# Softmax of the 64-wide attentions: per-head exponentials on ScalarE, scores laid out head by head

### Which function is being tuned?

```python
def _L1_xattn_ref(hidden_states, encoder_hidden_states, Wq, Wk, Wv, Wo, bo):
    ...
    scores = jnp.einsum('bhsd,bhkd->bhsk', q, k) * scale
    probs = jax.nn.softmax(scores, axis=-1)
    out = jnp.einsum('bhsk,bhkd->bhsd', probs, v)
    out = out.transpose(0, 2, 1, 3).reshape(B, S, H * Dh)
    out = out @ Wo + bo
...
    x = x + _L0_xattn_ref(_layernorm(x, axis=-1), ctx_768, ...)
    x = x + _L0_ffn_ref(_layernorm(x, axis=-1), ...)
    x = x + _L1_xattn_ref(_layernorm(x, axis=-1), ctx_768, ...)
```

### Which lines change?

The scores are kept head by head: `RA` and `u` in DRAM have the order head, then key. VectorE takes the maximum with its sign turned. ScalarE does one exponential per head, 77 columns each, straight from PSUM, with the turned maximum as bias and the sum of the row as second output; the scale is folded into the weights. VectorE inverts the sums and multiplies the exponentials by them in SBUF; the subtraction and the sum on VectorE and the multiplication on GpSimd are gone. The scores of the next batch now wait for the exponentials. The copies of the `u` chunks inside the first attention move from ScalarE to VectorE; the stores of `u` move from ScalarE's queue to SyncE's, are split at batch boundaries, and write 512 B at a time where whole rows of 8 KB were written before. The order of the work of a batch is changed on all engines, with one batch more in flight (`weigh` two steps after the scores).

```diff
+def batches_of(c):
+    first, end = c * P, min((c + 1) * P, UROWS)
+    return [(b, max(first, b * NK), min(end, (b + 1) * NK)) for b in range(first // NK, (end - 1) // NK + 1)]
+def pieces_stored(n, c):
+    both = [sum(len(batches_of(i)) for i in range(c % 2, last + 1, 2)) for last in (UCHUNKS - 1, c)]
+    return 16 * (n * both[0] + both[1])
...
-            sp.wait_ge(emptied, STAGE_END["g0"])
-            for b in range(NB):
-                load_u(ATT[0], b)
+            def store_u(n, c):
+                for b, r0, r1 in batches_of(c):
+                    sp.dma_start(u_d[n][b * KW:(b + 1) * KW, :].rearrange("(h k) d -> k h d", k=NK)[r0 - b * NK:r1 - b * NK, :, :],
+                                 u_rows[c % 2][r0 - c * P:r1 - c * P, :].rearrange("k (h d) -> k h d", d=D)).then_inc(u_stored[c % 2], 16)
+            sp.wait_ge(emptied, STAGE_END["u0"])
+            store_u(0, 0)
+            load_u(ATT[0], 0)
+            sp.wait_ge(emptied, STAGE_END["u1"])
+            store_u(0, 1)
+            load_u(ATT[0], 1)
+            load_u(ATT[0], 2)
+            for t in range(NB - 2):
+                for c in range(UFIRST, UCHUNKS):
+                    if (4 * (c - UFIRST) + 3) // UPARTS == t:
+                        sp.wait_ge(u_ready, 4 * (c - UFIRST) + 4)
+                        store_u(0, c)
+                if URING <= t + 2 < NB:
+                    load_u(ATT[0], t + 2)
...
+                if last_layer >= 3:
+                    for c in range(UCHUNKS - 2):
+                        sp.wait_ge(emptied, STAGE_END["g1"] + 4 * c + 4)
+                        store_u(1, c)
                 sp.wait_ge(zeroed, 16 * 3)
                 sp.wait_ge(scattered, RT[0].scatter0 + 16 * NB * RT[0].k)
                 for i, (t0, t1) in enumerate(ROW_PIECES):
                     sp.dma_start(rows0[:, t0:t1, :], rows_d[0][t0 * P:t1 * P, :].rearrange("(t p) d -> p t d", p=P))\
                         .then_inc(rows_loaded[i], 16)
+                if last_layer >= 3:
+                    for c in range(UCHUNKS - 2, UCHUNKS):
+                        sp.wait_ge(emptied, STAGE_END["g1"] + 4 * c + 4)
+                        store_u(1, c)
...
-                def normalise(b, half):
-                    pool.wait_ge(rs_ready, 2 * (L.batch0 + b) + half + 1)
-                    z = PW[b % 2][:, half * HEADS:(half + 1) * HEADS, :]
-                    rs = rs_w[b % 2][:, half * HEADS:(half + 1) * HEADS].rearrange("p (h o) -> p h o", o=1)
-                    g.tensor_tensor(z, z, spread(rs, 2, NK), ALU.mult).then_inc(pn_ready, 1)
                 if R is not None:
                     for tile in range(5):
                         gather(R, tile // 2, tile % 2)
                 for b in range(NB):
-                    normalise(b, 0)
-                    normalise(b, 1)
                     if R is not None and b + 5 < NB:
...
-                        pe.wait_ge(z_ready, 2 * (B + b - 1) + half + 1)
+                        pe.wait_ge(p_ready, 2 * (B + b - 1) + half + 1)
...
-                    if g == 0 and b + 2 < NB:
-                        turn_x(b + 2, bank[4 + m % 2][:, 3 * P:4 * P])
+                    if g == 0 and b + 3 < NB:
+                        turn_x(b + 3, bank[4 + m % 2][:, 3 * P:4 * P])
...
-                    turn_x(b, bank[6 + b][:, 0:P])
+                    turn_x(b, bank[6 - b][:, 0:P])
                 scores(0, 0)
                 scores(0, 1)
-                for t in range(NB + 1):
+                turn_x(2, bank[6][:, 0:P])
+                for t in range(NB + 2):
+                    if t > 1:
+                        weigh(t - 2)
+                    value_step(UPARTS * t)
+                    if 0 < t <= NB:
+                        turn_p(t - 1, 0)
+                        turn_p(t - 1, 1)
+                    value_step(UPARTS * t + 1)
                     if t + 1 < NB:
                         scores(t + 1, 0)
-                    value_step(UPARTS * t)
+                    value_step(UPARTS * t + 2)
+                    if 0 < t <= NB:
+                        turn_p(t - 1, 2)
                     if t + 1 < NB:
                         scores(t + 1, 1)
-                    value_step(UPARTS * t + 1)
-                    if t > 0:
-                        weigh(t - 1)
-                    value_step(UPARTS * t + 2)
-                    if t < NB:
-                        for g in range(3):
-                            turn_p(t, g)
...
-                    st.empty(copy(heads[:, :, q % 2, :], b[0:C, :].rearrange("p (j d) -> p j d", j=4)))
+                    st.empty(a(heads[:, :, q % 2, :], b[0:C, :].rearrange("p (j d) -> p j d", j=4), ACT.Copy, scale=ATT[n].scale))
...
-            def rows_free(n, c):
-                if c >= 2:
-                    act.wait_ge(u_stored[c % 2], 16 * (UCHUNKS // 2 * n + c // 2))
-            def store_rows(n, c):
-                rows = min(P, UROWS - c * P)
-                act.dma_start(u_d[n][c * P * H:(c * P + rows) * H, :].rearrange("(r h) d -> r (h d)", h=H),
-                              u_rows[c % 2][0:rows, :]).then_inc(u_stored[c % 2], 16)
             def value_chunk(n, c):
                 rows = min(P, UROWS - c * P)
-                rows_free(n, c)
+                if c >= 2:
+                    act.wait_ge(u_stored[c % 2], pieces_stored(n, c - 2))
                 for j in range(4):
                     b = st.take()
                     st.empty(copy(u_rows[c % 2][0:rows, j * 512:(j + 1) * 512], b[0:rows, :]))
-                act.wait_ge(emptied, st.n)
-                store_rows(n, c)
...
-                    act.wait_ge(z_ready, 2 * (B + b) + half + 1)
-                    z = ZN[b % 2].rearrange("p (k h) -> p k h", h=H)[:, :, half * HEADS:(half + 1) * HEADS]
-                    a(z, z, ACT.Exp, scale=L.scale).then_inc(p_ready, 1)
-                def value_step(p):
-                    if L.n == 0 and p < 4 * (UCHUNKS - UFIRST):
-                        ch, j = UFIRST + p // 4, p % 4
-                        rows = min(P, UROWS - ch * P)
-                        if j == 0:
-                            rows_free(0, ch)
-                        act.wait_ge(u_psum, p + 1)
-                        copy(u_rows[ch % 2][0:rows, j * 512:(j + 1) * 512], WU_BANK[0:rows, :]).then_inc(u_ready, 1)
-                        if j == 3:
-                            act.wait_ge(u_ready, p + 1)
-                            store_rows(0, ch)
+                    act.wait_ge(mx_ready, 2 * (B + b) + half + 1)
+                    for h in range(half * HEADS, (half + 1) * HEADS):
+                        at = h % 4 * NK
+                        last = a(ZN[b % 2][:, h * NK:(h + 1) * NK], bank[h // 4][:, at:at + NK], ACT.Exp,
+                                 bias=mx16[b % 2][:, h:h + 1], accum_out=sums_w[b % 2][:, h:h + 1])
+                    last.then_inc(p_ready, 1)
...
                 for t in range(NB + 1):
                     if t < NB:
                         exps(t, 0)
-                    value_step(UPARTS * t)
+                    if t == 0:
+                        turned_x(2, bank[6][:, 0:P])
+                    else:
+                        turned_p(t - 1, 0)
+                        turned_p(t - 1, 1)
                     if t < NB:
                         exps(t, 1)
-                    value_step(UPARTS * t + 1)
-                    value_step(UPARTS * t + 2)
-                    if t < NB:
-                        for g in range(3):
-                            turned_p(t, g)
+                    if t > 0:
+                        turned_p(t - 1, 2)
...
                 B = L.batch0
-                def softmax(b, half):
+                def maxima(b, half):
                     dve.wait_ge(s_psum, 2 * (B + b) + half + 1)
                     src = psum[:, half * 1024:(half + 1) * 1024].rearrange("p (u x) -> p u x", u=2)[:, :, 0:QW]\
                         .rearrange("p u (h k) -> p u h k", k=NK)
                     m = mx16[b % 2][:, 8 * half:8 * half + 8].rearrange("p (u h) -> p u h", u=2)
-                    c.link(v.tensor_reduce(m, src, AX.X, ALU.max))
-                    dst = PW[b % 2][:, half * HEADS:(half + 1) * HEADS, :].rearrange("p (u h) k -> p u h k", u=2)
-                    tt(dst, src, spread(m.rearrange("p u (h o) -> p u h o", o=1), 3, NK), ALU.subtract).then_inc(z_ready, 1)
-                def sums(b, half):
+                    v.tensor_reduce(m, src, AX.X, ALU.max, negate=True).then_inc(mx_ready, 1)
+                def normalise(b, half):
                     dve.wait_ge(p_ready, 2 * (B + b) + half + 1)
                     at = slice(half * HEADS, (half + 1) * HEADS)
-                    z = PW[b % 2][:, half * HEADS:(half + 1) * HEADS, :]
-                    c.link(v.tensor_reduce(rs16[:, at], z, AX.X, ALU.add))
-                    v.reciprocal(rs_w[b % 2][:, at], rs16[:, at]).then_inc(rs_ready, 1)
```

(45 more changed lines are left out.)

### Where does the old version spend its time?

One profiled execution on the slowest core, in us unless ns is written; L12 is line 12 of the kernel. 1 busy time (PEld: TensorE's weight loads), 2 busy tenths in 40 slices (PEclk: granted clock), 3 DMA queues, 4 the chain that ended last, 5 costly groups with the idle time before them and its releaser, 6 DMA issues.

```text
span 1196.0 us, 16800 instructions
## 1 busy us (share of the span) xinstructions
PE 925.4 (77%) x5201; PEld 662.1 (55%) x5202; DVE 643.4 (54%) x1783; ACT 457.9 (38%) x992; POOL 368.4 (31%) x441
## 2 busy tenths in 40 slices
PE   4989997899995767677879973859985688967870
PEld 4546665654583645554467863536664567754440
DVE  1337878520015999985577761303334788664341
ACT  4655553376632332232236642413322344531220
POOL 5013333154024545433012310451114533105125
PEclk8999999899996779887889996779998698978895
DMA  7724452106653222220000002511111100001112
GB/s 206 233 78 169 143 168 65 36 36 228 239 154 90 56 78 77 73 78 1 1 1 1 2 7 85 191 51 47 46 48 37 35 14 10 1 1 39 46 46 72
DMA packets 90268, 89.38 MB, mean 75 GB/s; under 512 B 10167, under 2 KB 77499, under 8 KB 87739
## 3 DMA queue, kind: packets, MB, share of 16 engines
q1 hardware_dynamic: 76675, 45.94, 13.4%
q0 software_dynamic: 9104, 21.25, 5.5%
q10 hardware_dynamic: 4424, 21.34, 4.7%
HBM read 50.01 MB, written 37.22 MB: 73 GB/s over the span
## 4 chain that ended last, share of the span: by engine, by line
PE 52%; DVE 23%; issue 6%; POOL 6%; ACT 5%; DMA 4%; ACTq 2%; SPq 1%; POOLq 0%; DVEq 0%
PE psum L900 6%; PE psum L1168 5%; PE psum L887 5%; PE psum L1029 5%; POOL rows L764 4%; PE psum L1185 4%; DVE rs L1840 4%; PE psum L1016 3%; PE psum L950 3%; DVE RA L1834 3%; PE psum L916 2%; DVE X L1857 2%; PE psum L1311 2%; PE psum L1176 2%; ACTq L1688 2%
## 5 line engine op out<-in xcount | busy, mean ns | idle before, releaser
L695 POOL TENSOR_TENSOR RA<-RA,rs_w 128x616 f32<-128x616 f32 x64 | 99.3, 1553 | 227.8 <-DVE rs_w L1841 227.8
L1385 ACT ACTIVATE RH<-psum 128x384 f32<-128x384 f32 (+6 forms) x236 | 103.3, 477 | 95.0 <-PE psum L1016 42.4
L916 PE MATMUL psum<-R,xnT 128*128 128x308 f32 x256 | 95.0, 515 | 33.3 <-DVE RA L1834 30.8
L764 POOL DMA_INDIRECT rows<-XN,to_row x80 | 77.0, 962 | 127.1 <-DVE texp L2007 103.6
L2069 DVE COPY RH<-psum 128x512 f32<-128x512 f32 (+1 forms) x62 | 37.0, 596 | 107.4 <-PE psum L1176 105.1
L916 PEld LDWEIGHTS psum<-R,xnT 128*128 128x128 f32 x256 | 55.6, 230 | 63.1 <-issue 52.3
L1840 DVE TENSOR_REDUCE rs<-RA 128x8 f32<-128x616 f32 x64 | 75.6, 1182 | 25.4 <-ACT RA L1446 25.3
L887 PE MATMUL psum<-RH,CT 97*128 97x512 f32 (+1 forms) x160 | 78.0, 614 | 8.5 <-ACT RH L1385 6.0
L1029 PE MATMUL psum<-RH,R 128*72 128x128 f32 x640 | 83.4, 281 | 0.0
L791 POOL DMA_DIRECT2D outs<-row_out x62 | 33.6, 541 | 147.0 <-DVE row_out L2076 147.0
L1385 ACT ACTIVATE R<-psum 128x385 f32<-128x385 f32 (+2 forms) x114 | 59.6, 528 | 49.0 <-issue 19.7
(11 more groups left out here) (274 smaller groups left out, 1854.3 us busy)
## 6 DMA issues: line engine op xcount, KB each, us to landing
RP<-u SPq DMA_DIRECT2D x32, 576.0 KB, 4.2
u<-RV ACTq DMA_DIRECT2D x10, 1024.0 KB, 4.2
u<-RM ACTq DMA_DIRECT2D x8, 1024.0 KB, 4.0
RW<-in_L_ffn_w_dram SPq DMA_DIRECT2D x16, 256.0 KB, 2.9
R<-in_L_ffn_experts_w_dram SPq DMA_DIRECT2D x16, 256.0 KB, 3.3
outs<-row_out POOLq DMA_DIRECT2D x62, 64.0 KB, 1.8
rows<-zero_tile POOLq DMA_DIRECT2D x1, 2560.0 KB, 19.5
R<-in_L_ffn_Wl_ND2H_dram SPq DMA_DIRECT2D x1, 2048.0 KB, 11.1
```

The source lines that it names most:

```text
L695: g.tensor_tensor(z, z, spread(rs, 2, NK), ALU.mult).then_inc(pn_ready, 1)
L764: g.indirect_dma_start(R.rows[:, :], bass.IndirectOffsetOnAxis(ap=to_row[k][:, t:t + 1], axis=0), XN[:, t * D:(t + 1) * D], None).then_inc ...
L916: last = mm(bank[u][:, 0:QW], xnT[b % 2][:, :], T_all[:, b * KW + u * QW:b * KW + (u + 1) * QW], start=True, stop=True)
L1385: return a(o, i, ACT.Copy)
```

### How fast was the old version?

| what | value |
|---|---|
| time, median of three runs | 1206.19 us |
| the profiled execution's own time | 1197.61 us |
| span of the profile, mean granted TensorE clock | 1196.0 us, 0.881 of full speed |
| TensorE matmuls, weight loads | busy 925.4 us (77%), 662.1 us (55%) |
| VectorE, ScalarE, GpSimd | busy 643.4 us (54%), 457.9 us (38%), 368.4 us (31%) |
| two batches of the second attention (subtraction at 444.81 to the one at 466.13) | 21.3 us |
| one batch of the first attention, early (109.17 to 118.41) and late (185.11 to 193.27) | 9.2 us, 8.2 us |
| store of one chunk of `u` (1024 KB), issue to landing, median | 4.0 to 4.2 us |
| read of one batch of `u` (576 KB), issue to landing, median | 4.2 us |

### What happened to the run time?

The edit cost 3.2% of the run time.

The kernel became slower: 1243.25 us median of four runs (1238.97 to 1246.17), beside 1206.03 us before; the ratio is 1.032, with a 95% interval of 1.026 to 1.038. The range of the prediction, 1156 to 1208 us, does not hold it.

What follows compares the result with a forecast made beforehand. ScalarE was to replace VectorE as the second attention's limit, at 8.5 us a batch with handovers. Gains of 34 and 3 us less 4 and 7 gave about 26 us gained: 1180 us, between 1156 and 1208.

Steps and rivals of the forecast that it cites:

- VectorE loses 4.8 us and gains 1.6 us a batch: Second attention: VectorE drops subtraction and sum, gains the multiplication at 0.80 us per half batch, and alone runs at about 7.5 us.
- 0.30 to 0.42 us a head on ScalarE, 8.5 us a batch: Second attention: exponentials take 4.8 to 6.7 us a batch, copies about 1.7 us; 8.5 us a batch with the handovers.
- The 34 us that this was to save: Second attention: 16 batches were to save about 2.1 us each, with ScalarE as the new limit.
- The first attention gains little, about 3 us in its late batches: First attention: TensorE bounds the early batches and its work is unchanged, so only late batches gain, about 3 us.
- Written 512 B at a time, the stores should slow the stage by about 7 us: Stage of the `u` chunks: DMA already has a share of 0.78 over 38 us; 512 B stores cost about 7 us.
- 34 + 3 - 4 - 7, about 26 us gained: Whole kernel: gains in second and first attention, less the longer pipeline and the slower stores, about 26 us gained.
- The 4 us for the longer pipeline: Whole kernel: a cost of about 4 us set against the gains for the longer pipeline.
- The way to end slower that was named: Both attentions: a head takes 0.6 us, a batch 11.3 us, the kernel about 1270 us; chance of slower 0.12.

### Why was the prediction wrong?

**The main cause.** The softmax gained what it was to gain; the stores that came with the new layout lost more. They are cut at batch boundaries, and the rate at which a piece drained went by its row count: 53 and 23 rows (primes) at 22 GB/s, with a DMA share of 0.07, about one of 16 engines, 74 rows (2 x 37) at 44 GB/s, 76 rows (4 x 19) at 87 GB/s. In the stage in which the folded values are computed the kernel before, with whole chunks of 128 rows, moved 301 GB/s. That stage grew from 40.0 to 90.0 us, the expert MLP behind it, whose rows and weights stand in the same queue, from 59.4 to 75.3 us, and such pieces stalled the first attention by about 13 us. With nothing changed but the cuts, at multiples of 16 rows, the kernel took 1183.98 us instead of 1243.25 us (the kernel before took 1200.2 us beside the one and 1206.03 us beside the other); with whole chunks of 128 rows, stored in an order that the reads do not follow, it took 1172.1 us, 0.976 of the kernel before. With the old run length of 8 KB and the same cuts it was still 1224.71 us, and with the old queue for the ten stores of that stage 1236.19 us, each in one run.

**"VectorE loses 4.8 us and gains 1.6 us a batch": right.** The multiplication on the straight layout took 0.80 us, as the narrow attentions' subtraction had, and VectorE's busy time in the second attention fell from 154.1 to 97.4 us.

**"0.30 to 0.42 us a head on ScalarE, 8.5 us a batch": right, at the low end for the head.** A head started every 0.30 us, with the read of its sum in an instruction of its own that overlaps the next exponential. Two batches of the second attention took 17.1 us (sums into X 7.8 and 9.3 us apart) where they took 21.3 us before, so 8.55 us a batch. The 34 us that this was to save came out as 27.8 us, because 2.1 us were counted for all 16 batches. Before the change only the batches up to the eleventh came every 10.65 us (sums into X from 406.40 to 512.93): these ten steps took 106.5 us and now take 84.4 us. The last five took 32.3 us and now take 33.4 us, and the stretch up to the first sum is 6.8 us shorter.

**"The first attention gains little, about 3 us in its late batches": too low, and hidden by the stall.** The early batches, bound by TensorE, came every 8.6 us, as against 8.7 to 9.2 us before. With whole chunks the first attention took 137.4 us, 6.9 us less than before, of which 2.2 us lie in the last seven batches and the rest in the early ones and at the start; in the changed kernel it took 150.5 us, because the store of 53 rows held up the next product of `u` for its buffer (one batch came after 20.0 us).

**"Written 512 B at a time, the stores should slow the stage by about 7 us": the step that failed.** Its size is near for what it names, though no row stood behind it: with whole chunks, in runs of 512 B and on SyncE's queue, the stage was 8.5 us longer than before. But the prediction priced the stores by their bytes and the length of their runs alone and put the third property that the diff changes, the count of rows of each DMA, at nothing, without a reason. Between the changed kernel and the run with whole chunks that term was 41.5 us in the stage (90.0 against 48.5), 15.9 us in the MLP (75.3 against 59.4) and 13.1 us in the first attention (150.5 against 137.4), 70.5 us in all. A rate read from stores of 128 rows does not hold for 53 rows.

**"34 + 3 - 4 - 7, about 26 us gained": without the missing term the sum comes out, in part by luck.** With whole chunks the two attentions, the stage of the folded values and the MLP together were 26.5 us shorter than before (386.6 against 413.1 us). The second attention gave 28.1 us instead of 34, the first 6.9 us instead of 3, and the stores cost 8.5 us instead of 7. The 4 us for the longer pipeline do not show: the first sum into X came 22.0 us after the start of the first attention and 23.6 us after that of the second, where it came after 24.5 and 30.3 us before.

**The way to end slower that was named was another.** It was a costly second output on ScalarE (0.6 us a head). The head took half of that; the kernel became slower by the stores.

What is left open: with pieces of multiples of 16 rows and short rests the kernel was still about 12 us slower than with whole chunks; whether the rests or the number of DMAs (94 instead of 20) cost that was not separated. The profile does not name the engine that a packet ran on: that one, two or four of the 16 worked is read from the shares and the rates.

### What carries over to other kernels?

When a change re-cuts a transfer, look at the count of the outermost dimension of each piece before its bytes: here, in the same runs of 512 B, the stage with stores of 128 rows moved 239 GB/s and 53 rows drained at 22 GB/s. If a cut has to fall on an odd boundary, cut once more into a multiple of 16 and a rest, as the run with that edit alone did (1183.98 instead of 1243.25 us), or choose a layout in DRAM that needs no cut. And a low DMA share in a stage that waits for DMA can mean that few engines carry the load, as here (0.07, with TensorE busy for 3.70 of 14 us), and not that the transfers are small.

### What did the runs show of the hardware?

- While a piece on one engine drains, issuing the next store takes long: the two pieces of 53 and 75 rows held SyncE's queue for 18.69 us, where a store of 128 rows was issued in 0.36 us (median). The slow piece thus delays unrelated transfers behind it; on ScalarE's queue it held up ScalarE itself, for up to 17.87 us.
- The sum as second output of an activation is a separate instruction (244 ns mean) that overlaps the activations around it; exponential, bias and sum of 128 x 77 from PSUM came every 0.30 us.
- The piece of 53 rows drained at 22 GB/s in runs of 512 B and at 31 GB/s in runs of 8 KB, at a DMA share of 0.07 and 0.08, about one engine of 16.
- The granted clock followed the stalls: 1.00 in the stage of the chunks before (the level of 2.4 GHz), 0.70 on average after, and 0.50 (the level of 1.2 GHz) in the 10 us in which TensorE had no work in the run with rows of 8 KB.
